# A decoder layer: xh products ordered by kind, an output bias moved to VectorE, and several small reorderings

**Profile.** The page is one execution under the profiler, slowest core; times in us unless marked ns, Lnnn a source line. Parts: engine busy times, 40 slices in busy tenths (PEclk is TensorE's granted clock), DMA queues, the critical chain, the costliest instruction groups (busy, mean ns, idle before and its releaser), DMA issues.

```text
span 200.1 us, 3970 instructions
## 1 busy us (share of the span) xinstructions
PE 183.0 (91%) x1486; PEld 171.0 (85%) x1486; DVE 144.6 (72%) x301; ACT 117.2 (59%) x218; POOL 95.6 (48%) x111
## 2 busy tenths in 40 slices
PE   8799999998999999877999999799999999999910
PEld 8589997987678788777999999799999999999910
DVE  1678958988828788789799985898795959673200
ACT  2455976514854644442286876996977959592000
POOL 1676003773302365662257888824880736332460
PEclk9958999999999999999999999999999999999985
DMA  5999999768600514056010159999697634040422
GB/s 159 329 422 435 224 186 185 153 216 316 287 3 0 203 44 130 2 139 238 3 49 25 52 161 375 352 365 362 156 300 193 215 47 46 6 52 3 49 25 25
DMA packets 9534, 32.68 MB, mean 163 GB/s; under 512 B 1572, under 2 KB 5556, under 8 KB 7098
## 3 DMA queue, kind: packets, MB, share of 16 engines
q1 hardware_dynamic: 6224, 28.56, 44.0%
q0 software_dynamic: 2976, 3.69, 10.7%
q10 hardware_dynamic: 315, 0.17, 0.4%
HBM read 28.57 MB, written 3.85 MB: 162 GB/s over the span
## 4 chain that ended last, share of the span: by engine, by line
PE 73%; DVE 8%; DMA 5%; issue 4%; POOL 4%; ACT 3%; SPq 0%; DVEq 0%; POOLq 0%
PE bank L768 16%; PE bank L770 15%; PE bank L769 15%; PE bank L904 5%; PE bank L924 4%; PE bank L933 4%; DMA x_all<-in_x_dram 3%; PE bank L1010 2%; DMA out_dram<-y_sb,put_idx 2%; DVE xh L1226 2%; PE bank L761 2%; PE bank L1041 1%; POOL w_lo L440 1%; DVE gx L1225 1%; PE bank L959 1%
## 5 line engine op out<-in xcount | busy, mean ns | idle before, releaser
L495 POOL DMA_INDIRECT out_dram<-y_sb,put_idx x16 | 30.2, 1885 | 34.6 <-DMA out_dram<-y_sb,put_idx 18.8
L1131 DVE TENSOR_TENSOR w_lo<-raw,w_hi 128x2048 fp32r<-128x2048 f32 (+1 forms) x22 | 37.0, 1701 | 8.5 <-ACT w_hi L552 8.4
L552 ACT ACTIVATE w_hi<-raw 128x2048 fp32r<-128x2048 f32 (+1 forms) x22 | 31.1, 1443 | 11.7 <-PE bank L770 9.0
L768 PE MATMUL bank<-xeT_hi,w_hi 128*128 128x240 f32 x128 | 35.9, 280 | 1.2 <-issue 1.1
L770 PE MATMUL bank<-xeT_hi,w_lo 128*128 128x240 f32 x128 | 35.2, 275 | 0.0
L769 PE MATMUL bank<-xeT_lo,w_hi 128*128 128x240 f32 x128 | 35.2, 275 | 0.0
L768 PE MATMUL bank<-w_hi,hid_hi 128*120 128x256 f32 x120 | 33.7, 281 | 0.0
L770 PE MATMUL bank<-w_hi,hid_lo 128*120 128x256 f32 x120 | 33.7, 281 | 0.0
L769 PE MATMUL bank<-w_lo,hid_hi 128*120 128x256 f32 x120 | 33.6, 280 | 0.0
L711 ACT ACTIVATE hid<-bank,vec 128x240 f32<-128x240 f32 x64 | 24.7, 459 | 3.7 <-PE bank L770 3.4
L768 PEld LDWEIGHTS bank<-xeT_hi,w_hi 128*128 128x128 f32 x128 | 24.2, 189 | 1.6 <-issue 1.6
(11 more groups left out here) (211 smaller groups left out, 422.4 us busy)
## 6 DMA issues: line engine op xcount, KB each, us to landing
raw<-in_w_dram SPq DMA_DIRECT2D x16, 1024.0 KB, 7.5
yT<-in_y_turned_dram SPq DMA_DIRECT2D x1, 2896.0 KB, 17.3
yr<-in_y_rows_dram SPq DMA_DIRECT2D x1, 2200.7 KB
b_sb<-in_b_dram SPq DMA_DIRECT2D x1, 960.0 KB
wa<-in_w_att_dram SPq DMA_DIRECT2D x1, 899.0 KB, 9.4
out_dram<-x_all SPq DMA_DIRECT2D x2, 400.0 KB
xn_dram<-xn_all SPq DMA_DIRECT2D x2, 400.0 KB
wl<-in_w_lru_dram SPq DMA_DIRECT2D x3, 256.0 KB, 7.1
```

The costliest lines, as they stand in the source:

```text
L495: pool.indirect_dma_start(out, bass.IndirectOffsetOnAxis(ap=put_idx[:, h:h + 1], axis=0), y_sb[:, e % 2, j, :], None, bounds_check=OUT_ROW ...
L552: ins = act.activation(split_of(u)[0][:, cols], raw[u % RAW][:, cols], ACT.Copy)
L768: pe.matmul(dst, a[0], b[0], start=first, stop=False, **kw)
L1131: ins = dve.tensor_tensor(lo[:, cols], raw[u % RAW][:, cols], hi[:, cols].bitcast(F32), ALU.subtract)
```

**Starting point.**

| what | value |
|---|---|
| median of 3 runs | 201.53 us (200.91 to 202.0) |
| profiled execution, its time | 201.88 us |
| profiled execution, its span | 200.1 us |
| TensorE matmul busy | 183.0 us (91%) |
| VectorE busy | 144.6 us (72%) |
| ScalarE busy | 117.2 us (59%) |
| GpSimd busy | 95.6 us (48%) |
| chain that ended last, by engine | TensorE 73%, VectorE 8%, DMA 5% |
| mean granted clock of TensorE | 0.967 |

**Computes.**

```python
# 1: recurrence over the 100 tokens of a batch
dx = x @ W_dx + b_dx                      # x with 16 position features
xh = jnp.sqrt(1 - a_expit ** 2) * (x @ W_x + b_x)
gate_x = jax.nn.sigmoid(xh @ W_gx + b_gx)
gate_a = jax.nn.sigmoid(xh @ W_ga + b_ga)
a = gate_a * a_expit
h = ai * h + jnp.sqrt(1 - ai_sq) * xi     # xi = gate_x * xh, token by token
x = x + (dx + h @ W_o + b_o) / 2
# 2: cross attention
scores = jnp.einsum('bqe,bke->bqk', q, k) * scale
attn = jax.nn.softmax(scores, axis=-1)
x = x + jnp.einsum('bqe,ef->bqf', out, Wo) + bo
# 3: experts, top 2 of 8 by softmax(x @ Wg + bg), 240 rows for each expert
h = jax.nn.gelu(jnp.einsum('ecd,edf->ecf', buf, W1) + b1[:, None, :], approximate=True)
ye = jnp.einsum('ecf,efd->ecd', h, W2) + b2[:, None, :]
```

**Change tried.** In the front, GpSimd takes the root of batches 2 and 3, and VectorE their bias, ahead of other work, and ScalarE scales all eight batches. The xh products of a group run both halves of the output side by side, kind by kind, and the second turn stands behind all products of the first group, with fill matmuls around it. The output bias of the attention is added to one row by VectorE between the second and the third scan, in place of a matmul, and the dx products of the last pair stand ahead of the h products. The first halves of the scores of batches 0 and 1 begin before the second half of q, the probabilities of batch 0 are turned before the turn of the second group, and the first weights are split in quarters. Before the routing, the roots on GpSimd stand ahead of the splits of batches 4 and 5, batch 6 is scaled ahead of batch 7's sum, and batch 7 is scaled behind the chosen experts. The raw loads from the seventh on wait for the rows of expert 2 and no longer for those of expert 3. The host places the column of ones in the context rows and in the value weights at the first row of the second half, where the bias is added; the select row for the matmul of the bias is gone.

```diff
...
-LN_ACT = 6
+LN_ACT = 8
 KW_START, KW_TURN, KW_TAIL = 60, (2, 0, 3, 1), (16, 8, 10, 6, 18, 16, 8)
...
-            sp.wait_ge(got[2], 32)
+            sp.wait_ge(got[1], 32)
             for u in range(RAW + 2, 2 * E):
...
             rstd_pair(0)
-
+            rstd_pair(1)
             pool.wait_ge(ld_vec, 16)
...
                                ALU.mult, ALU.min).then_inc(nlog_ready, 1)
-            for p in range(1, B // 2):
+            for p in range(2, B // 2):
                 rstd_pair(p)
...
                     split_rows(b - 2)
-                if b == B - 3:
-                    split_low(B - 4)
-                if b == B - 2:
-                    split_low(B - 3)
-            split_low(B - 2)
-            split_low(B - 1)
+            for b in range(B - 4, B):
+                split_low(b)
...
             ln_scale(1)
+            ln_scale(2)
+            ln_scale(3)
             act.wait_ge(nlog_ready, 1)
             act.activation(nlog[:, :], nlog[:, :], ACT.Exp).then_inc(elog_ready, 1)
-            ln_scale(2)
-            ln_scale(3)
             act.wait_ge(ld_wx, 16)
...
             turn_high(1)
-            gate_high(L_GX)
...
             xh_high(1)
+            gate_high(L_GX)
             xh_high(2)
...
-            h_high(0)
-            h_high(1)
-            h_high(2)
-
             act.wait_ge(pe_setup, 1)
             act.activation(m_hi[:, :, :], bank[6][:, 0:KD * DA], ACT.Copy).then_inc(m_hi_ready, 1)
+            h_high(0)
             act.activation(qb[:, 0:1], bank[6][:, 400:401], ACT.Copy)
...
                            ACT.Copy).then_inc(setup_ready, 1)
-            h_high(3)
+            for n in range(1, 2 * NG):
+                h_high(n)
             load_table(3, ACT.Exp)
...
             act.wait_ge(pe_x2, 4)
-            w_high(0)
+            w_high(0, 4, 0)
             exp_of(0)
-            turn_high(3)
+            w_high(0, 4, 1)
             for b in range(B):
...
                     exp_of(b + 1)
-                for part in {0: (0,), 1: (1, 2), 2: (3,)}.get(b, ()):
-                    w_high(1, 4, part)
+                if b == 0:
+                    turn_high(3)
+                    w_high(0, 4, 2)
+                if b in (1, 2):
+                    w_high(1, 4, 2 * b - 2)
+                    w_high(1, 4, 2 * b - 1)
                 if 3 <= b < B - 1:
...
                     q_evac(1)
+                    w_high(0, 4, 3)
                 if b >= 2:
...
             rows_high(B - 2)
-            act.wait_ge(xn_ready, 2 * B)
-            rows_high(B - 1)
             act.activation(tokq[:, 0, :], cst[0:S, C_TOKH:C_TOKH + KB], ACT.Copy)
...
             act.activation(e2[:, :], dlog[:, :], ACT.Exp).then_inc(e2_ready, 1)
+            act.wait_ge(xn_ready, 2 * B)
+            rows_high(B - 1)
             load_table(4, ACT.Gelu_apprx_tanh)
...
-            def xh_products(g, m):
-                dst, ms = bank[2 + 2 * g + m][:, 0:GT], slice(m * P, (m + 1) * P)
+            def xh_products(g):
+                halves = [(bank[2 + 2 * g + m][:, 0:GT], slice(m * P, (m + 1) * P)) for m in range(2)]
                 pe.wait_ge(wx_hi_ready, 1)
...
                     pe.wait_ge(turn_hi, 2 * g + k + 1)
-                    pe.matmul(dst, wx_hi[:, k, ms], xnT_hi[:, k, tok(g)], start=k == 0, stop=False)
+                    for dst, ms in halves:
+                        pe.matmul(dst, wx_hi[:, k, ms], xnT_hi[:, k, tok(g)], start=k == 0, stop=False)
                 pe.wait_ge(wx_lo_ready, 1)
                 for k in range(KD):
-                    pe.matmul(dst, wx_lo[:, k, ms], xnT_hi[:, k, tok(g)], start=False, stop=False)
+                    for dst, ms in halves:
+                        pe.matmul(dst, wx_lo[:, k, ms], xnT_hi[:, k, tok(g)], start=False, stop=False)
                 for k in range(KD):
                     pe.wait_ge(turn_lo, 2 * g + k + 1)
-                    mm = pe.matmul(dst, wx_hi[:, k, ms], xnT_lo[:, k, tok(g)], start=False, stop=k == KD - 1)
-                mm.then_inc(pe_xh, 1)
-
-            xh_products(0, 0)
+                    for dst, ms in halves:
+                        mm = pe.matmul(dst, wx_hi[:, k, ms], xnT_lo[:, k, tok(g)], start=False, stop=k == KD - 1)
+                        if k == KD - 1:
+                            mm.then_inc(pe_xh, 1)
+
+            xh_products(0)
+            keep_clock(4, 6)
             turn(1, bank[0:2])
-            xh_products(0, 1)
-            xh_products(1, 0)
-            xh_products(1, 1)
+            keep_clock(10, 6)
+            xh_products(1)
...
             def gate_products(w, g):
+                pe.wait_ge(wgate_lo, 1 if w == L_GA else 2)
+                if w == L_GA and g == 0:
+                    for k in range(KD):
+                        pe.wait_ge(xh_lo_ready, k + 1)
+                        for m in range(2):
+                            ms = slice(m * P, (m + 1) * P)
+                            mm = split_mm(bank[m][:, 0:GT], (wl_hi[:, w - 1, k, ms], wl_lo[:, w - 1, k, ms]),
+                                          (xh_hi[:, k, tok(0)], xh_lo[:, k, tok(0)]), k == 0, k == KD - 1)
+                            if k == KD - 1:
+                                mm.then_inc(pe_gate, 1)
+                    return
                 pe.wait_ge(xh_lo_ready, 2 * g + 2)
-                pe.wait_ge(wgate_lo, 1 if w == L_GA else 2)
                 for m in range(2):
...
                 pe.wait_ge(stk_split, 2)
-                if pair >= 2:
+                if pair == 3:
+                    pe.wait_ge(bo_ready, 1)
                     pe.wait_ge(setup_ready, 2)
+                if pair == 2:
+                    pe.wait_ge(setup_ready, 1)
                     pe.wait_ge(m_lo_ready, 1)
...
                 for k in range(KD):
-                    pe.matmul(bank[7][0:DH, m * D:(m + 1) * D], wa[:, k, A_WV + m * DH:A_WV + (m + 1) * DH],
-                              wa[:, k, A_WO:A_WO + D], start=k == 0, stop=m == 0 and k == KD - 1)
-            pe.matmul(bank[7][0:DH, D:2 * D], rows_sb[0:1, R_SEL:R_SEL + DH], rows_sb[0:1, R_BO:R_BO + D],
-                      start=False, stop=True).then_inc(pe_setup, 1)
+                    mm = pe.matmul(bank[7][0:DH, m * D:(m + 1) * D], wa[:, k, A_WV + m * DH:A_WV + (m + 1) * DH],
+                                   wa[:, k, A_WO:A_WO + D], start=k == 0, stop=k == KD - 1)
+            mm.then_inc(pe_setup, 1)
...
             dx_products(1)
+            dx_products(3)
             h_products(0)
...
             dx_products(2)
-            dx_products(3)
             h_products(2)
...
+            def first_scores():
+
+                pe.wait_ge(x2_ready, 2)
+                for m, n in ((0, P), (1, DB)):
+                    pe.wait_ge((q0_ready, q1_ready)[m], 1)
+                    for b in range(2):
+                        mm = pe.matmul(bank[4 + b][0:S, 0:CE], qT[0:n, m, row_tok(b)],
+                                       yT[0:n, m, b * CE:(b + 1) * CE], start=m == 0, stop=m == 1)
+                        if m == 1:
+                            mm.then_inc(pe_score, 1)
+
             def scores(b):
-                if b >= 2:
-                    pe.wait_ge(probs_ready, b - 1)
-                else:
-                    pe.wait_ge(x2_ready, 4)
+                pe.wait_ge(probs_ready, b - 1)
                 pe.wait_ge(q0_ready, b // GB + 1)
...
                     pe.wait_ge(pT_ready, b)
+                else:
+                    pe.wait_ge(x2_ready, 4)
                 for c in range(NC):
...
             pe.wait_ge(ld_yT, 16)
-            scores(0)
-            scores(1)
-            turn(3, bank[0:2])
+            first_scores()
             pe.wait_ge(ld_yr, 16)
...
                     scores(b + 2)
+                if b == 0:
+                    turn(3, bank[0:2])
                 if b >= 3:
...
-            def turn_low(n):
+            def turn_low(n, ks=range(KD)):
                 hi, lo = (xnT_hi, xnT_lo) if n < 2 else (qn_hi, qn_lo)
-                for k in range(KD):
+                for k in ks:
                     dve.wait_ge(turn_hi, 2 * n + k + 1)
...
             bias_pair(0)
+            bias_pair(1)
             stats_pair(2)
-            bias_pair(1)
             stats_pair(3)
-            bias_pair(2)
...
             dve.reciprocal(ae[:, :], nlog[:, :]).then_inc(ae_ready, 1)
+            bias_pair(2)
             dve.wait_ge(wx_hi_ready, 1)
...
                               ALU.subtract).then_inc(wx_lo_ready, 1)
-            ln_scale(0, B - 2)
-            ln_scale(0, B - 1)
-            turn_low(0)
+            turn_low(0, (0,))
+            bias_pair(3)
+            turn_low(0, (1,))
             dve.wait_ge(pe_tabs, 2)
...
             xh_evac(0)
+            xh_evac(1)
             turn_low(1)
-            xh_evac(1)
             xh_low(0)
...
                                        ALU.mult, ALU.add).then_inc(h_ready, 1)
+                if n == 1:
+                    dve.wait_ge(setup_ready, 2)
```

(33 more changed lines are left out.)

**After the run.** New time over old: 1.0122, so slower.

The kernel became slower: against the kernel before the ratio is 1.0122, with a 95% interval of 1.0082 to 1.0163. The executions compared took 204.05 and 204.37 us. The profiled execution took 204.05 us, with a span of 202.2 us in place of 200.1 us.

What follows compares the result with a forecast made beforehand. With TensorE busy 91% of a serial program's span, only waits on its chain and its clock count. 1.0 - 0.3 + 0.8 + 0.6 + 1.1 = 3.2 us takes 201.5 to 198.3 us, range 195.8 to 200.7.

Steps and rivals of the forecast that it cites:

- experts' term: Experts: the raw load, issued one gather earlier, ends ScalarE's 2.69 us wait and TensorE's 1.15 us loss; 1.1 us gained.
- strongest way to a slower kernel: Clock falls, fills and second-turn wait cost 1 us, early raw loads make TensorE await expert 3's rows 3 us; about 203 us.
- Front: First xh products: batches 2 and 3 scaled 0.5 to 0.9 us sooner, clock may hold; 1.0 us gain counted.
- six pairs of products at full clock: In the front: would save 3.0 us, with fill matmuls and the wait for the second turn taking back about 1.
- Setup: Moving dx pair 3 ahead fills a gap, but the bias add between two VectorE scans costs; 0.3 us lost.
- Scores: TensorE's 0.77 us idle for the second half of q goes, as first halves begin earlier; 0.8 us gained.
- Tail: Before routing: batch 6's turn waits 0.47 us; batch 7's 0.41 us scaling moves into the wait for counts; 0.6 us gained.

**Why the prediction was wrong.**

The forecast was 198.3 us (195.8 to 200.7), faster with 0.78; the measured kernel took about 204.2 us, 1.2% more than before. The experts' term failed by its sign: 1.1 us gained in the forecast, 4.9 us lost in the profiles, as much as the miss of 5.9 us.

The main cause: the raw loads of the experts' weights now start at the rows of expert 2, while the gather of expert 3's rows is still in flight. Three loads of 1 MB are in flight beside it, the DMA share is 0.98 to 1.07 from 112 to 116 us, the gather's second half lands after 8.5 us in place of 4.2 us, and TensorE waits 3.20 us, the last part of it and 6 us behind it at half clock. With the line that lets these loads go changed alone in the kernel before, the ratio was 1.0194 (1.0140 to 1.0247), with a median of 205.47 us; with that line alone put back in the changed kernel, two executions took 199.48 and 199.75 us, without the wait.

- Experts, forecast 1.1 us gained, measured about 4.9 us lost between the rows of experts 2 and 4. The step that failed: "The load is now issued one gather earlier: 1.1 us". It read from the profile that ScalarE waits 2.69 us for the load and TensorE 1.15 us behind it, and took an earlier load for free. The 1.15 us did go; what it left out of the sum is what else uses the DMA engines in that stretch. The profile before had it: the DMA share was 0.05 to 0.40 from 112 to 117 us, while the second half of the gather of expert 3 was in flight, and 0.93 to 1.13 from 119 to 126 us, where the loads ran. The forecast named this collision as its strongest way to a slower kernel, with a wait of 3 us for the gather; the wait came as described, but had too small a chance. The half clock behind it was not in that sentence at all: it put the fall of the clock in the front. From the turn of expert 3's rows to that of expert 4's the changed kernel took 14.41 us, and a kernel with such a wait (2.98 us) and full clock behind it 11.50 us, so the half clock cost 2.91 us, and 3.20 + 2.91 - 1.15 = 4.96 us makes up the loss.
- The wish behind the step was sound. With a single raw load let go early, the gather landed after 5.3 us, neither wait was left, and the kernel took 198.16 us in the median of five, a ratio of 0.9814 (0.9776 to 0.9853). That is the forecast's time, but by another change than the one forecast.
- The Trainium skill's page "DMA: Bandwidth & Descriptors", section "Issuing engines are not separate DMA queues", says that transfers issued by sync and by gpsimd run on the same 16 DMA engines and interleave. The traces agree: raw loads from SyncE's queue lengthened a gather from GpSimd's from 4.4 us without a load to 5.3 with one and 8.5 with three. Whether the engines or the memory behind them are the narrow point was not separated.
- Front, forecast 1.0 us, measured 2.1: the mechanism was right and the size was too small. With batches 2 and 3 scaled right behind 0 and 1 the granted clock was 1.00 from 8 to 20 us, where it had been 0.50 from 10 to 16, and the first gate product began at 16.65 us in place of 19.18. The last gate activation and the table load behind it came 2.11 us earlier (26.81 and 28.92 us), as 0.36 us of TensorE idle now stands within the gates. In the profile of the kernel with fills ahead of both later waits the clock fell in the front all the same, to 0.50 from 11 to 14 us. The forecast's 3.0 us for six pairs of products at full clock was misread: it took the durations of rows, which overlap. By their starts the six pairs took 3.94 us (11.56 to 13.72 and 14.96 to 16.74), and at 0.36 us a pair, as from 16.74 us on, they would take 2.2, so 1.7 us were to be had. The parts of the front were not run apart.
- Setup (the bias added on VectorE between two scans), forecast 0.3 us lost: nothing was lost. The lead over the kernel before is 2.11 us ahead of the scans and 2.10 us at the last turn behind them (42.72 and 44.82 us). The bias add took 0.30 us, but the multiply behind it took 0.99 us in place of 1.29.
- Scores, forecast 0.8 us gained: nothing was gained. They began 3.04 us ahead of the kernel before (46.54 and 49.58 us) and the products of q 2.11 us, as the wait of 0.77 us for q is gone. But TensorE then stood idle 0.75 us, until the probabilities of batch 0 were written, and their product with the context was only 2.13 us ahead; the turn of the second group, which had covered that time, now stands behind.
- Tail, forecast 0.6 us: the chosen experts were written 2.94 us ahead, 0.8 us more than at the last projection, but only 0.3 us arrived at the first expert's rows (2.45 us ahead). One VectorE operation, own, took 0.67 us in place of 0.19, while GpSimd split batch 7 from 88.38 to 89.10 us; that the split is the cause was not shown. By it TensorE is idle 1.03 us ahead of those rows in place of 0.55, which may have a price outside the forecast, told under the hardware below.

With late loads as before, the rest of the change made 2.4 us (199.6 against 202.0 us), against 2.1 in the forecast. That is luck: the front gave 1.1 us more than its term and the setup 0.3 more, the scores 0.8 less and the tail 0.3 less. It also holds for two of four executions only; the other two took 205.96 and 207.07 us, where one of 29 executions of the kernel before took over 203 us (207.61).

**What to carry to other kernels.**

An earlier load is free only if nothing with a nearer deadline shares the DMA engines. Look up, in the stretch into which the load moves, which small transfer is in flight and how much time lies between its landing and its use: here a gather of 4.2 us landed about 1 us ahead of its use, one load of 1 MB fitted into that and left nothing, and three did not fit. Let go only the load that is late, not all that stand behind it; and price a TensorE wait of some us with the half clock that can follow it (2.91 us here).

**What the runs showed of the hardware.**

The clock does not follow from the wait alone. In a wait of 3.20 us (the changed kernel) and of 3.21 us (the kernel before with early loads) it fell to 0.50, the lower of the two levels of 1.2 and 2.4 GHz, and stayed there for 6 and 3 us of work behind it; in the first it fell at 118.2 us, about 2.5 us into the wait. In a wait of 2.98 us, in the kernel with a longer fill ahead of the first expert's rows, it stayed at 1.00.

Ahead of the first expert's rows the kernels differ. The changed kernel, and below it the kernel before:

```profile
89.89 0.46 PE L1035 MATMUL bank<-hid_hi,xn_hi 100*128 100x240 f32 x2 [1.03 <-DVE hid_hi L1406]
```

```profile
92.34 0.47 PE L1010 MATMUL bank<-hid_hi,xn_hi 100*128 100x240 f32 x2 [0.55 <-DVE hid_hi L1379]
```

The same 1.03 us of idle TensorE was followed by a clock of 1.00 in the profiles of the changed kernel and of that with late loads, and by 0.50 from 91 to 103 us in those of the kernel with one early load and of the kernel whose wait for expert 3 alone is filled with 56 matmuls. With one early load such an execution took 204.83 us, and the other four 197.64 to 198.22. With 0.55 and 0.68 us of idle time (the kernel before, without and with early loads) and with 32 fill matmuls there in place of 16 (two kernels) no profile has it. So the longer idle time is a likely cause of the long executions of the changed kernels, but eight profiles do not show it, and with 32 fills and the bare wait one of nine executions still took 207.20 us. The Trainium skill's page "TensorE: Matmul & The Clock Gate", Part 1, section "What's actually happening", says that the monitor of TensorE's activity runs free of the kernel's start, so that the moment of change differs from run to run. The traces agree, as far as so few profiles can show it: the same 1.03 us was followed by either level. The spread of the times fits: the changed kernel's four executions span 204.05 to 210.06 us, and ten with both gaps filled span 201.17 to 203.69 us.
